# Mixture attention: expert masks read back from HBM by DMA in place of select matmuls

## The chip, the cores and the metric

The kernel runs on one core of a Trainium2 chip. The metric is the device time of one execution in microseconds (us), the median of several executions of the same program. The engines of the core are named as in the profile: PE (TensorE, matmuls), DVE (VectorE), ACT (ScalarE), POOL (GpSimd) and SP (SyncE, which only issues DMAs here). Line numbers such as L794 are lines of the kernel's file.

## The reference

The program is a small vision tower: 16 images of 96 x 96 become 38 tokens each of width 256 (608 tokens in all). Two layers follow, each an attention and a feed-forward part added to the stream. The change touches only the feed-forward part of the first layer, a mixture attention with 8 heads and 8 experts per head:

```python
def _L0_ffn_ref(x, w_q, w_k, w_gate, value_experts, output_experts):
    q, k = heads(x @ w_q), heads(x @ w_k)                 # 8 heads of 64
    gates = sigmoid(heads(x @ w_gate))                    # b h n e
    sel = argmax(gates, axis=-1)
    gm = one_hot(sel, EXPERTS) * gates
    values = einsum('bhne,ehdk,bnd->bhnk', gm, value_experts, x)
    attn = softmax(causal(einsum('bhid,bhjd->bhij', q * SCALE, k)))
    out = einsum('bhij,bhjk->bhik', attn, values)
    out = einsum('bhne,ehkd,bhnk->bhnd', gm, output_experts, out)
    return out.sum(axis=1)
```

So for every token and head exactly one expert is chosen (top 1 of 8), and the value and the output of a token pass through that expert's matrices only.

## The kernel before, in words

Features lie on the partitions, tokens on the free axis: a tile of 128 partitions holds a pair of heads (64 features each), and 608 tokens are worked on in two halves of 304 (`HT`). There are four pairs of heads, `c` = 0 to 3, and for each pair eight experts, `e`. The index `j` = 8 c + e numbers the 32 combinations.

No tokens are gathered. Every expert's values are computed for all tokens, and masks keep what was chosen. The mask `chosen[j]` is a tile of 128 x 608: row p is 1 for the tokens whose head (the first of the pair on partitions 0 to 63, the second on 64 to 127) chose expert e. It is used twice: by the predicated copy of `value(j)`, which writes the chosen tokens of an expert's values into `vt` (L1542; for e = 0 it is a plain copy, L1538), and eight steps later by `mask(c, e)` (L1571), which multiplies the attention's output, split into a high and a low part, by the mask before the matmuls of `through_expert(c, e)`. Eleven masks are held at a time (`MASKS`).

How a mask is made before the change: the gate's one-hot rows (64 of them: 2 heads x 4 pairs x 8 experts) are transposed by PE (L841), copied by ACT to `onehot_t` (64 x 608, bf16; L1217), and for each j and each half `choose(j)` multiplies them by a constant 0/1 matrix of 64 x 128 that repeats one row over 64 partitions (L794); ACT copies the result from PSUM into `chosen[j]` (L1201).

PSUM tiles that PE fills go through a ring of four banks (`RING`), in one fixed order written by `psum_order()`. Before PE opens tile n, it waits until the reader of tile n - 4 (ACT or DVE) has emptied that bank. In the loop over the experts of pair c + 1 the order in a step is: the scores of the next pair (`score1`, in the first four steps), the two `sel` tiles of `choose`, the two `val` tiles of `value`.

Matmuls in float32r are made precise by splitting: each operand is a high part and a low part, and three matmuls (L608, L609, L610) take the place of one. Weight pieces arrive by DMA from SP into three raw buffers (`RAW`), ACT writes the high part (`split`, L1094), POOL the low part (L1749), which increments `lo_done`; a raw buffer is free for the next piece when POOL is done. `SPLITS1` says in which step ACT splits which piece. SP's list was one loop over the 30 pieces: wait for `lo_done`, issue the load.

One step of the loop is, on PE: `through_expert(c, e)`, the scores of the next pair (e < 4), `choose`, `value`. On DVE: `mask(c, e + 2)`, the evacuation of the scores, the copies of `value`, softmax sums (`weights1`, L1527 to L1530). After the sixth step PE transposes the softmax weights of the next pair (`weights_transposed`, L803), which ACT has scaled (`weight1`, L1209) with DVE's sums, then the values (L812), then multiplies them (`weighted_values`, L826).

Of the kernel before, what the change touches and what calls it, by code (L numbers as in the profile page):

```python
# [70 lines left out]
def psum_order():  # L71
# [47 lines left out]
    def choose(j):  # L119
        if j < E0 * C1:  # L120
            for hf in halves:
                add("act", "sel", j, hf)
# [9 lines left out]
    for hf in halves:  # L132
        add("act", "onehot_t", hf)
# [99 lines left out]
MASKS = 11  # L233


def build(nc, io):
    with ExitStack() as ctx:
# [103 lines left out]
        prob1 = [by_group(cut(1216)) for _ in range(2)]  # L341
        prob1t = by_group(cut(1216))
# [46 lines left out]

        ring = [ctx.enter_context(nc.psum_tensor(f"ring{i}", [128, 512], F32)) for i in range(RING)]  # L390
# [10 lines left out]
        piece_loaded = [sem(f"piece_loaded{i}") for i in range(RAW)]  # L401
        mlp_loaded = [sem(f"mlp_loaded{i}") for i in range(6)]
# [84 lines left out]

        def part1(parts, i):
# [12 lines left out]
        def _(sp):  # L501
# [8 lines left out]
            for n, (_, width) in enumerate(PIECES):  # L510

                if n >= RAW:
                    sp.wait_ge(lo_done, n - RAW + 1)
                sp.dma_start(raw[:, n % RAW, 0:width],
                             io["pieces"][:, FIRST_AT[n]:FIRST_AT[n + 1]]).then_inc(piece_loaded[n % RAW], 16)
                if n == RAW - 1:
                    load("csb", csb_bits[:, :])
                elif n == 2 * RAW:

                    for name, dst in (("dora0", dora_w[0]), ("dora1", dora_w[1]), ("gate1", wgate1), ("k2", wk2),  # L520
                                      ("out2", wout2), ("choice", choice3)):
                        load(name, dst)
            for m in range(2 * E3):
# [18 lines left out]
        def _(pe):  # L542
# [245 lines left out]
            def choose(j):  # L788
                if j < E0 * C1:
                    c, e = j // E0, j % E0  # L790
                    sel = constb("select")[0:64, (e * C1 + c) * 128:(e * C1 + c + 1) * 128]
                    for hf in range(2):
                        p = open_tile("sel", j, hf)
                        mm(p[:, 0:HT], sel, onehot_t[0:64, hf * HT:(hf + 1) * HT],  # L794
                           start=True, stop=True).then_inc(tiles_filled, 1)
# [47 lines left out]
            pe.wait_ge(act_evac, evacuated("onehot_t", 1))  # L843
# [3 lines left out]
            for c in range(-1, C1):  # L847
                for e in range(E0):
# [5 lines left out]
                    if 0 <= c < C1 - 1 and e < 4:  # L854
                        score1(c + 1, e)
                    if c < C1 - 1 and e < E0 - 2:
                        choose(E0 * (c + 1) + e + 3)
# [8 lines left out]
                if c < C1 - 2:  # L866
                    if c >= 0:
                        project1(c + 2)
                    for e in range(2):
                        choose(E0 * (c + 2) + e + 1)  # L870
# [158 lines left out]
        def _(act):  # L1029
# [165 lines left out]
            def choose(j):  # L1195
                if j < E0 * C1:
                    if j >= MASKS:
                        act.wait_ge(masked, j - MASKS + 1)
                    for hf in range(2):
                        act.wait_ge(tiles_filled, filled("sel", j, hf))  # L1200
                        A(chosen[j % MASKS][:, hf * HT:(hf + 1) * HT], bank("sel", j, hf)[:, 0:HT],  # L1201
                          ACT.Copy).then_inc(act_evac, 1)
# [12 lines left out]
            for hf in range(2):  # L1215
                act.wait_ge(tiles_filled, filled("onehot_t", hf))
                A(onehot_t[0:64, hf * HT:(hf + 1) * HT], bank("onehot_t", hf)[0:64, 0:HT],  # L1217
                  ACT.Copy).then_inc(act_evac, 1)
# [3 lines left out]
            for c in range(-1, C1):  # L1222
                for e in range(E0):
                    if c < C1 - 1 and e < E0 - 2:
                        choose(E0 * (c + 1) + e + 3)
# [24 lines left out]
                if c < C1 - 2:  # L1250
                    if c >= 0:
                        project1(c + 2)
                    for e in range(2):
                        choose(E0 * (c + 2) + e + 1)
# [50 lines left out]
        def _(dve):  # L1305
# [225 lines left out]

            def value(j):
                for hf in range(2):
# [5 lines left out]
                    else:  # L1539
                        dve.wait_ge(act_evac, evacuated("sel", j, hf))  # L1540
# [23 lines left out]
            def mask(c, e):  # L1564
# [5 lines left out]
                dve.wait_ge(act_evac, evacuated("sel", i, 1))  # L1570
# [5 lines left out]
            value(0)  # L1576
# [375 lines left out]
```

## Time and profile before

| what | value |
|---|---|
| median of 3 runs | 513.0 us (512.96, 513.0, 521.06) |
| the profiled execution | 520.14 us, its span 518.1 us |
| mean granted TensorE clock of the profiled execution | 0.904 of full speed |
| busy in the span | PE 432.5 us, DVE 287.6 us, ACT 193.2 us, POOL 173.2 us |
| DMA | 30.30 MB moved, 58 GB/s over the span |
| mixture attention in the profile | roughly from 190 to 380 us |

The median is that of whole executions; the span of the profile runs from the first to the last instruction of one execution. A group of instructions in the profile gives the line, the engine, what is written and read, the count, the busy time and the mean duration, then the idle time of the engine before them and what ended it.

### The profile page before, as it was taken

The page shows a single profiled execution, that of the slowest core. Times are in us where ns is not written, and L with a number is a line of the kernel's source. Part 1 is how long each engine was busy: PE and PEld are TensorE (multiplying, and loading weights), DVE is VectorE, ACT ScalarE, POOL GpSimd, SP SyncE. Part 2 cuts the span into 40 slices and gives each one's busy share as a digit, 9 for nine tenths or more (in the row PEclk, how much of TensorE's full clock was granted, in tenths as well). Part 3 has the DMA queues.
Part 4 walks back from the last instruction along what each step waited for, and adds up shares of the span by engine and source line. Part 5 has one row for each costly group of instructions (what it writes and reads, how often), then busy time and mean ns, then how long its engine had stood idle before and what let it go on. Part 6 is the DMA issues. An engine that isn't in the chain of part 4 may idle for free.

```text
span 518.1 us, 8736 instructions
## 1 busy us (share of the span) xinstructions
PE 432.5 (83%) x3457; PEld 379.9 (73%) x3457; DVE 287.6 (56%) x525; ACT 193.2 (37%) x417; POOL 173.2 (33%) x171
## 2 busy tenths in 40 slices
PE   6899989987875579999989989996959558649997
PEld 4679888876765467878878879886947345549997
DVE  0574566576664466447866775686663944362111
ACT  2454643343542375642444354353023232203121
POOL 0169888688967330310230331230000310110000
PEclk9979989998996696899999999999898978559997
DMA  9624100001121100110121215111000000002811
GB/s 311 231 82 168 43 2 16 27 20 42 28 56 61 41 9 32 27 45 33 42 62 40 83 51 195 40 42 41 1 0 3 1 3 1 1 0 81 281 47 49
DMA packets 10840, 30.30 MB, mean 58 GB/s; under 512 B 1832, under 2 KB 3368, under 8 KB 10672
## 3 DMA queue, kind: packets, MB, share of 16 engines
q1 hardware_dynamic: 9216, 28.24, 17.3%
q10 hardware_dynamic: 1584, 1.50, 0.8%
q8 instruction: 28, 0.46, 0.4%
q14 instruction: 12, 0.10, 0.1%
HBM read 29.11 MB, written 0.62 MB: 57 GB/s over the span
## 4 chain that ended last, share of the span: by engine, by line
PE 61%; DVE 18%; POOL 10%; issue 6%; ACT 2%; DMA 1%; DVEq 0%; ACTq 0%; POOLq 0%
PE ring L608 8%; PE ring L609 6%; PE ring L610 6%; POOL act_hl L1763 4%; PE acc L608 4%; PE acc L609 3%; PE acc L610 3%; PE ring L588 3%; PE ring L1004 3%; PE ring L993 3%; PE ring L599 3%; POOL region_x L1792 3%; PE ring L758 2%; DVE region_x L1452 2%; PE ring L1023 2%
## 5 line engine op out<-in xcount | busy, mean ns | idle before, releaser
L1749 POOL TENSOR_TENSOR w_lo<-raw,w_hi 128x1024 fp32r<-128x1024 f32 (+1 forms) x30 | 70.0, 2339 | 144.6 <-ACT w_hi L1094 144.5
L608 PE MATMUL ring<-hn_hi,w_hi 128*128 128x304 f32 x256 | 86.3, 337 | 16.2 <-DVE region_x L1445 7.4
L609 PE MATMUL ring<-hn_lo,w_hi 128*128 128x304 f32 x256 | 80.1, 313 | 0.0
L610 PE MATMUL ring<-hn_hi,w_lo 128*128 128x304 f32 x256 | 79.7, 311 | 0.0
L608 PEld LDWEIGHTS ring<-hn_hi,w_hi 128*128 128x128 f32 x256 | 50.6, 198 | 27.6 <-DVE region_x L1445 8.6
L608 PE MATMUL acc<-act_hl,w_hi 128*128 128x304 f32 x160 | 52.4, 328 | 13.4 <-DVE act_hl L1469 10.7
L1571 DVE TENSOR_TENSOR act_hl<-region_x 128x1216 fp32r<-128x1216 f32 x32 | 53.2, 1674 | 1.9 <-PE acc L610 1.6
L609 PE MATMUL acc<-act_hl,w_hi 128*128 128x304 f32 x160 | 51.1, 320 | 0.0
L610 PEld LDWEIGHTS ring<-hn_hi,w_lo 128*128 128x128 f32 x256 | 50.8, 199 | 0.0
L610 PE MATMUL acc<-act_hl,w_lo 128*128 128x304 f32 x160 | 50.8, 318 | 0.0
L609 PEld LDWEIGHTS ring<-hn_lo,w_hi 128*128 128x128 f32 x256 | 50.7, 198 | 0.1
L1763 POOL TENSOR_TENSOR act_hl<-region_x,cst 114x456 fp32r<-114x456 f32 (+1 forms) x64 | 44.3, 726 | 6.9 <-PE ring L679 6.9
L1201 ACT ACTIVATE region_x<-ring 128x304 f32<-128x304 f32 x64 | 23.4, 424 | 56.0 <-PE ring L794 38.8
L608 PEld LDWEIGHTS acc<-act_hl,w_hi 128*128 128x128 f32 x160 | 32.6, 204 | 14.2 <-issue 14.0
L1542 DVE COPY_PREDICATED region_x<-region_x,ring 128x304 f32<-128x304 int32 x56 | 27.5, 501 | 20.3 <-PE ring L610 20.3
L1094 ACT ACTIVATE w_hi<-raw 128x1024 fp32r<-128x1024 f32 (+1 forms) x30 | 29.4, 991 | 9.4 <-PE acc L610 6.1
L609 PEld LDWEIGHTS acc<-act_hl,w_hi 128*128 128x128 f32 x160 | 32.8, 205 | 0.0
L610 PEld LDWEIGHTS acc<-act_hl,w_lo 128*128 128x128 f32 x160 | 32.8, 205 | 0.0
L1792 POOL TENSOR_TENSOR region_x<-region_x,minus_half 128x16 f32<-128x16 f32 x8 | 27.5, 3437 | 9.1 <-DVE region_x L1463 9.1
L1812 POOL TENSOR_TENSOR region_x<-region_x 128x320 f32<-128x320 f32 x8 | 5.8, 724 | 60.9 <-DVE region_x L1625 60.9
L1418 DVE SCALAR_TENSOR_TENSOR region_x<-region_x,ring 128x304 f32<-128x304 f32 x32 | 14.6, 469 | 11.3 <-ACT region_x L1133 11.1
L1452 DVE SCALAR_TENSOR_TENSOR region_x<-region_x 128x608 f32<-128x608 f32 x8 | 16.9, 2112 | 7.1 <-POOL region_x L1784 7.0
(212 smaller groups left out, 828.3 us busy)
## 6 DMA issues: line engine op xcount, KB each, us to landing
raw<-in_pieces SPq DMA_DIRECT2D x26, 512.0 KB, 3.6
region_x<-in_mlp SPq DMA_DIRECT2D x9, 512.0 KB, 4.9
raw<-in_mlp SPq DMA_DIRECT2D x7, 512.0 KB, 3.6
region_x<-in_patches SPq DMA_DIRECT2D x6, 288.0 KB, 5.3
csb<-in_csb SPq DMA_DIRECT2D x1, 1596.0 KB, 14.2
raw<-in_pieces SPq DMA_DIRECT2D x4, 256.0 KB, 2.6
region_x<-in_wlin ACTq DMA_DIRECT2D x6, 128.0 KB, 5.4
out_t<-region_x SPq DMA_DIRECT2D x4, 152.0 KB, 1.9
```

The lines of the kernel that those rows point to most:

```text
L588: last = mm(p[:, 0:rhs.shape[2]], w[:, kc, :], rhs[:, kc, :], start=(kc == 0), stop=(kc == KC - 1))
L608: mm(out, w[0][cols_w], x[0][cols_x], start=start, stop=False)
L609: mm(out, w[0][cols_w], x[1][cols_x], start=False, stop=False)
L610: return mm(out, w[1][cols_w], x[0][cols_x], start=False, stop=stop)
L1094: A(w_hi[:, n % SPLIT, 0:width], raw[:, n % RAW, 0:width], ACT.Copy).then_inc(hi_done, 1)
L1201: A(chosen[j % MASKS][:, hf * HT:(hf + 1) * HT], bank("sel", j, hf)[:, 0:HT], ACT.Copy).then_inc(act_evac, 1)
L1452: V.scalar_tensor_tensor(osb[l % 2], tanh_g[l % 3], 1.0, osb[l % 2], ALU.add, ALU.mult).then_inc(gn_gated, 1)
L1542: V.copy_predicated(vt[:, half], chosen[j % MASKS][:, half].bitcast(I32), data).then_inc(dve_evac, 1)
L1571: V.tensor_tensor(act_hl[:, :, o:o + T], gout_hl, chosen[i % MASKS].unsqueeze(1).to_broadcast([128, 2, T]), ALU.mult).then_inc(masked, 1)
L1749: G.tensor_tensor(w_lo[:, n % SPLIT, 0:width], raw[:, n % RAW, 0:width], w_hi[:, n % SPLIT, 0:width].bitcast(F32), ALU.subtract).then_inc( ...
L1763: last = G.tensor_tensor(out, take, upto, ALU.mult)
L1792: settle(G.tensor_tensor(gstd, gvar, minus_half[:, :], ALU.pow))
```

## The change

The select matmuls stay for the first four masks only. The transposed one-hot rows are now also copied by DVE, as float32, from PSUM to `onehot_rows` (the ring's reader of that tile becomes DVE; ACT's bf16 copy still feeds the first four masks). SP writes them to a scratch tensor in HBM, waits until they are there, and reads back each mask from the fifth on with two DMAs: one row of 608 float32, repeated over 64 partitions, for either head of the pair. Masks 4 to 10 are loaded at once after the store, masks 11 to 31 in the loop, each after the masking that frees its buffer (`masked`). The loads of masks stand in SP's list between the loads of weight pieces, which now follow the steps of `SPLITS1`. DVE waits for `chosen_loaded` where it waited for ACT's copy. `onehot_rows` lies where `prob1t` lies, so ACT waits for the store before it writes that.

```diff
+FROM_PE = 4
     for hf in halves:
-        add("act", "onehot_t", hf)
+        add("dve", "onehot_t", hf)
     for j in range(3):
         choose(j)
     value(1)
...
+            if c < 0 and e == 0:
+                choose(3)
             if c < C1 - 1 and e < E0 - 2:
-                choose(E0 * (c + 1) + e + 3)
                 value(E0 * (c + 1) + e + 2)
...
             for e in range(2):
-                choose(E0 * (c + 2) + e + 1)
                 value(E0 * (c + 2) + e)
...
+        def mask_loads(j):
+            return j // MASKS + (j % MASKS >= FROM_PE)
...
-            for n, (_, width) in enumerate(PIECES):
+            def load_piece(n):
+                width = PIECES[n][1]
                 if n >= RAW:
                     sp.wait_ge(lo_done, n - RAW + 1)
                 sp.dma_start(raw[:, n % RAW, 0:width], ...)
+            def load_mask(j):
+                c, e = j // E0, j % E0
+                if j >= MASKS:
+                    sp.wait_ge(masked, j - MASKS + 1)
+                for par in range(2):
+                    row = (2 * c + par) * E0 + e
+                    sp.dma_start(chosen[j % MASKS][64 * par:64 * par + 64, :],
+                                 onehot_hbm[row:row + 1, :].to_broadcast([64, T])).then_inc(chosen_loaded[j % MASKS], 16)
+            for n in range(16 + RAW):
+                load_piece(n)
...
+                if n == 15 + RAW - 1:
+                    sp.wait_ge(dve_evac, evacuated("onehot_t", 1))
+                    sp.dma_start(onehot_hbm[:, :], onehot_rows).then_inc(rows_written, 16)
+                    sp.wait_ge(rows_written, 16)
+                    for j in range(FROM_PE, MASKS):
+                        load_mask(j)
+            for c in range(-1, C1):
+                for e in range(E0):
+                    for n in SPLITS1[c].get(e, ()):
+                        if n + RAW < len(PIECES):
+                            load_piece(n + RAW)
+                    j = E0 * (c + 1) + e + 4
+                    if MASKS <= j < E0 * C1:
+                        load_mask(j)
...
# ACT
-                  ACT.Copy).then_inc(act_evac, 1)
+                  ACT.Copy).then_inc(onehot_bf_done, 1)
...
                         if c < 0:
                             project1(1)
+                            act.wait_ge(rows_written, 16)
...
# DVE
+            def mask_ready(j):
+                if j < FROM_PE:
+                    dve.wait_ge(act_evac, evacuated("sel", j, 1))
+                else:
+                    dve.wait_ge(chosen_loaded[j % MASKS], 32 * mask_loads(j))
...
             value(0)
+            for hf in range(2):
+                dve.wait_ge(tiles_filled, filled("onehot_t", hf))
+                dve.wait_ge(onehot_bf_done, hf + 1)
+                V.tensor_copy(onehot_rows[:, hf * HT:(hf + 1) * HT],
+                              bank("onehot_t", hf)[0:64, 0:HT]).then_inc(dve_evac, 1)
```

## Rows read from the trace of the kernel before

**Rows 1.** The page, parts 1 and 2: engines' busy us, TensorE clock by slice.

```profile
PE 432.5 (83%) x3457; PEld 379.9 (73%) x3457; DVE 287.6 (56%) x525; ACT 193.2 (37%) x417; POOL 173.2 (33%) x171
...
PEclk9979989998996696899999999999898978559997
```

**Rows 2.** Groups of instructions, 266 to 309.8 us: count, busy us, mean ns.

```profile
L1571 DVE TENSOR_TENSOR act_hl<-region_x 128x1216 fp32r<-128x1216 f32 x8 | 14.3, 1792 | 0.1
...
L1542 DVE COPY_PREDICATED region_x<-region_x,ring 128x304 f32<-128x304 int32 x14 | 6.8, 500 | 3.0 <-PE ring L610 3.0
...
L1527 DVE TENSOR_REDUCE region_x<-region_x 114x4 f32<-114x456 f32 (+1 forms) x4 | 1.8, 457 | 0.0
...
L794 PE MATMUL ring<-region_x,csb 64*128 64x304 bf16 x16 | 3.4, 293 | 0.0
```

**Rows 3.** Timeline, PE at a hand-over: start us, us, instruction; idle before.

```profile
266.01 1.19 PE L803 MATMUL ring<-cst,region_x 114*114 114x114 f32 x11 [1.77 <-ACT region_x L1209]
```

**Rows 4.** Line 794 on PE: ns min/median/max, first and last start us.

```profile
L794 PE MATMUL ring<-region_x,csb x64: 289/289/458, 203.6 to 345.0; 64*128 64x304 bf16 x64
```

**Rows 5.** Timeline, PE, value tiles with and without select matmuls between.

```profile
218.73 0.41 PE L608 MATMUL ring<-hn_hi,w_hi 128*128 128x304 f32 x1
...
220.95 0.41 PE L608 MATMUL ring<-hn_hi,w_hi 128*128 128x304 f32 x1
...
222.72 0.30 PE L608 MATMUL ring<-hn_hi,w_hi 128*128 128x304 f32 x1
...
224.39 0.30 PE L608 MATMUL ring<-hn_hi,w_hi 128*128 128x304 f32 x1
```

**Rows 6.** Timeline, PE, select matmuls behind a score tile.

```profile
281.69 0.42 PE L794 MATMUL ring<-region_x,csb 64*128 64x304 bf16 x2
282.04 0.41 PE L608 MATMUL ring<-hn_hi,w_hi 128*128 128x304 f32 x1
```

**Rows 7.** Timeline, PE, halves of value tiles that waited for DVE.

```profile
244.78 0.41 PE L608 MATMUL ring<-hn_hi,w_hi 128*128 128x304 f32 x1 [0.36 <-DVE region_x L1519]
...
342.17 0.41 PE L608 MATMUL ring<-hn_hi,w_hi 128*128 128x304 f32 x1 [1.25 <-DVE region_x L1519]
```

**Rows 8.** Timeline, ACT's one-hot copy, DVE's copy of value tile 4.

```profile
202.67 0.92 ACT L1217 ACTIVATE region_x<-ring 64x304 bf16<-64x304 f32 x2 [2.82 <-PE ring L841]
...
215.43 0.51 DVE L1542 COPY_PREDICATED region_x<-region_x,ring 128x304 f32<-128x304 int32 x1 [0.90 <-PE ring L610]
```

**Rows 9.** DMA: median us to landing; SP's issue; half a microsecond of a piece.

```profile
raw<-in_pieces SPq DMA_DIRECT2D x26, 512.0 KB, 3.6
...
out_t<-region_x SPq DMA_DIRECT2D x4, 152.0 KB, 1.9
...
L514 SPq DMA_DIRECT2D raw<-in_pieces x30: 327/328/468, 4.2 to 315.2; - x30
...
260.50:261.00 0.50, 0.50 (x4) 0.36 (x3) 0.47 (x3) 0.32 (x2) 0.00 (x0) 1.00 0.97 393
```

**Rows 10.** Timeline, DVE and POOL: fourth score, masks, POOL's split.

```profile
253.34 0.31 DVE L1519 TENSOR_TENSOR region_x<-ring,region_x 76x152 f32<-76x152 f32 x1
...
256.21 3.62 DVE L1571 TENSOR_TENSOR act_hl<-region_x 128x1216 fp32r<-128x1216 f32 x1
...
261.15 1.43 DVE L1571 TENSOR_TENSOR act_hl<-region_x 128x1216 fp32r<-128x1216 f32 x1
...
263.79 1.53 DVE L1530 TENSOR_TENSOR region_x<-region_x 76x2 f32<-76x2 f32 x1
...
256.16 2.38 POOL L1749 TENSOR_TENSOR w_lo<-raw,w_hi 128x1024 fp32r<-128x1024 f32 x1 [8.92 <-ACT w_hi L1094]
```

**Rows 11.** Timeline, PE, matmuls after long idle times.

```profile
166.72 0.59 PE L608 MATMUL acc<-act_hl,w_hi 128*128 128x304 f32 x1 [3.66 <-DVE act_hl L1469]
...
361.61 0.59 PE L608 MATMUL acc<-act_hl,w_hi 128*128 128x304 f32 x1 [2.69 <-DVE act_hl L1571]
...
367.72 0.30 PE L608 MATMUL acc<-act_hl,w_hi 128*128 128x304 f32 x1
```

More of the change, by code:

```diff
@@ L119, in choose @@
     def choose(j):
-        if j < E0 * C1:
-            for hf in halves:
-                add("act", "sel", j, hf)
+        for hf in halves:
+            add("act", "sel", j, hf)
     def value(j):
@@ L341, in build @@
         prob1 = [by_group(cut(1216)) for _ in range(2)]
+        onehot_rows = region_x[0:64, cut.at:cut.at + T]
         prob1t = by_group(cut(1216))
@@ L401, in build @@
         piece_loaded = [sem(f"piece_loaded{i}") for i in range(RAW)]
+        chosen_loaded = [sem(f"chosen_loaded{i}") for i in range(MASKS)]
+        rows_written = sem("rows_written")
+        onehot_bf_done = sem("onehot_bf_done")
         mlp_loaded = [sem(f"mlp_loaded{i}") for i in range(6)]
@@ L788, in choose @@
             def choose(j):
[L789 to L795, printed above, removed]
+                sel = constb("select")[0:64, j * C1 * 128:(j * C1 + 1) * 128]
+                for hf in range(2):
+                    p = open_tile("sel", j, hf)
+                    mm(p[:, 0:HT], sel, onehot_t[0:64, hf * HT:(hf + 1) * HT],
+                       start=True, stop=True).then_inc(tiles_filled, 1)
             def weights_transposed(c):
@@ L842, in _ @@
                 last.then_inc(tiles_filled, 1)
-            pe.wait_ge(act_evac, evacuated("onehot_t", 1))
+            pe.wait_ge(onehot_bf_done, 2)
             for j in range(3):
@@ L855, in _ @@
                         score1(c + 1, e)
+                    if c < 0 and e == 0:
+                        choose(3)
                     if c < C1 - 1 and e < E0 - 2:
-                        choose(E0 * (c + 1) + e + 3)
                         value(E0 * (c + 1) + e + 2)
@@ L1195, in choose @@
             def choose(j):
[L1196 to L1201, printed above, removed]
-                          ACT.Copy).then_inc(act_evac, 1)
+                for hf in range(2):
+                    act.wait_ge(tiles_filled, filled("sel", j, hf))
+                    A(chosen[j][:, hf * HT:(hf + 1) * HT], bank("sel", j, hf)[:, 0:HT],
+                      ACT.Copy).then_inc(act_evac, 1)
             def weight1(c, i):
@@ L1223, in _ @@
                 for e in range(E0):
-                    if c < C1 - 1 and e < E0 - 2:
-                        choose(E0 * (c + 1) + e + 3)
+                    if c < 0 and e == 0:
+                        choose(3)
                     if 0 <= c < C1 - 1 and e < 4:
@@ L1252, in _ @@
                         project1(c + 2)
-                    for e in range(2):
-                        choose(E0 * (c + 2) + e + 1)
             norm(2)
@@ L1576, in _ @@
             value(0)
+            for hf in range(2):
+                dve.wait_ge(tiles_filled, filled("onehot_t", hf))
+                dve.wait_ge(onehot_bf_done, hf + 1)
+                V.tensor_copy(onehot_rows[:, hf * HT:(hf + 1) * HT],
+                              bank("onehot_t", hf)[0:64, 0:HT]).then_inc(dve_evac, 1)
             for i in range(4):
```

7 lines of the change are left out of this document (3 added, 4 removed).

## The prediction

> **What bounds the kernel now.** I read the page first: TensorE is busy 432.5 of 518.1 us and no other engine comes near [rows 1]. Then I listed the instructions between two hand-overs of the mixture attention. A hand-over is the place where PE, having done the scores and values of the next pair of heads, transposes its weights (line 803); there are four, at about 226, 266, 310 and 354 us. In the stretch from 266 to 310 us the mask multiplication of line 1571 costs DVE 14.3 us, the predicated copies 6.8 us, and the 16 select matmuls are 3.4 us of PE's busy time [rows 2]. The timeline of PE, then that of DVE, ACT and POOL, show how they interlock: PE runs nearly without a gap through the steps (one expert each), and at each hand-over it stands still, 1.77 us at the one shown, until ACT has scaled the last weights [rows 3]. So PE sets the pace inside a stretch, and DVE's last softmax sums, with POOL's splitting of weights in their way, set its end. All 64 select matmuls lie between 203.6 and 345.0 us [rows 4]; nothing outside is touched.
>
> **Select matmuls removed.** Masks 4 to 31 lose their pair of matmuls, 28 pairs. A value projection of 12 matmuls starts 2.22 us after the one before it where a pair stands between (218.73 to 220.95), while 12 matmuls with nothing between take 1.67 us (222.72 to 224.39) [rows 5]. The pair costs 0.55 us, far more than the 0.25 us in which 2 x 304 columns stream at 2.4 GHz. Behind a score tile the pair starts at 281.69 and the projection at 282.04, so only 0.35 us goes, and less where it overlaps the scores [rows 6]; I take 0.30. Before the first hand-over go masks 4 to 8: 5 x 0.55 = 2.75 us. In the second stretch go 9 to 16, four plain and four behind scores: 3.4 us; in the third the same, 3.4 us; in the fourth 25 to 31: 3 x 0.55 + 4 x 0.30 = 2.85 us. Together 12.4 us.
>
> **PSUM ring.** With the select tiles in the ring of four banks, the second half of a projection reuses the bank of the same step's score, and PE waits for DVE to empty it: 0.36 us at 244.78, 1.25 us at 342.17, each with 0.1 us for the restart [rows 7]. Without select tiles that bank was emptied a step earlier. The four or so waits of a stretch come to 1.6 us, in the fourth 2.4: 5.6 us in all. If PE alone set the time, the gain would be 12.4 + 5.6 = 18.0 us, which is the upper end. ACT loses 56 copies that nobody waits for once the selects are gone: nothing.
>
> **One-hot rows, once.** DVE gets two 64 x 304 copies, about 0.5 us each like its other 304-wide ones, behind the first value tile; what follows them on DVE, the first softmax sums, is needed only at the hand-over. ACT's own copy ends at 203.6 us [rows 8], so DVE's end near 204.2, the store is issued then, and lands 1.9 us later if it costs what the output's 152 KB stores do [rows 9]. Mask 4 is issued at about 206.3 and lands near 209; value tile 4 reaches DVE at 215.4 now [rows 8], 214.3 then. Hidden by 5 us; masks 5 to 10 follow at about 1 us each against 1.67 us of use. Cost nothing; if a mask took 5 us, mask 7 would come some 6 us too late.
>
> **Mask transfers from 11 on.** Mask j may be loaded once the masking 11 before it is done, three steps ahead. SP issues a DMA in 0.33 us and moves 393 GB/s [rows 9], so 304 KB take 0.8 us. But SP is in order, and in four slots that matter the mask stands behind a weight piece that waits until POOL has split an earlier one: masks 13 and 15 (second stretch), 20 and 23 (third). Take 15. DVE ends the fourth score at 253.65; ACT's exponential, weights and split follow, then POOL's split, done at 258.54: 4.9 us [rows 10]. The piece lands 3.6 us after its issue [rows 9], the mask's two DMAs behind it 0.8 to 1.0 us later: 9.4 us after that score. DVE, from the same score, has before value tile 15: two copies 0.95, sums (a reduction and two small ones) 1.0, mask 1.43, copies 0.95, small sums 0.65, mask 1.43, 6.4 us in all [rows 2, 10], and 0.6 to 1.1 us of lock, for a mask multiplication that meets POOL's split takes 3.62 us in place of 1.43 [rows 10]. So the mask is about 2 us late. Today DVE needs 8.9 us there, waiting for PE; that slack goes with the selects. Queued behind DVE's wait are the copies and the last softmax sums, which ACT, and then PE at the hand-over, wait for.
>
> A rule of the Trainium skill speaks against the change here. Its page "SBUF — State Buffer", section "Door 1: The DMA port swizzle", says that a transfer into 64 partitions reaches only 8 of the 16 ports. By its 435 GB/s for all ports a mask would take an estimated 1.4 us and land 0.6 us later, and the sum would lose about 1.2 us. No row here shows a transfer into 64 partitions.
>
> **The sum.** First stretch: 2.75 us, all kept. In the second, PE could save 3.4 + 1.6 = 5.0 us. The fourth score ends about 3.05 us earlier (pairs 9 to 14, 2.3, and half of the ring's waits, 0.75, for DVE is then close to its own limit). With every mask in time DVE needs 7.1 us from there to tile 15 in place of 8.9 us, so the hand-over comes 3.05 + 1.8 = 4.85 us earlier. With mask 15 late it is 9.4 in place of 8.9 us, 3.05 - 0.5 = 2.55 us; some 0.45 us comes back, as POOL's next split, which stretches the last small multiplication of the sums to 1.53 us today [rows 10], is partly over by then: 3.0 us. The same walk through the third stretch gives 4.3 us, and 2.4 us with mask 20 late by another 1 us and mask 23 behind it. In the fourth no piece is left to load and no mask is late; DVE, held up by three splits, allows 3.9 of 5.2 us. That is 2.75 + 3.0 + 2.4 + 3.9 = 12.0 us. But PE then idles longer: at the second hand-over 1.77 + 5.0 - 3.0 = 3.8 us, at the third 1.77 + 5.0 - 2.4 = 4.4 us. After an idle of 3.66 us at 166.72, and even of 2.69 us at 361.61, the matmuls came at the half clock, 1.2 in place of 2.4 GHz; after the latter 24 of them took 6.1 us, where 24 x 0.139 = 3.3 us is the full rate [rows 11]. One such fall costs up to 2.8 us; between nothing and that I take 2.0, since some of the slow work lies beside the waits for DVE and ACT that follow a hand-over. Two falls: 4.0 us. What is left is 8.0 us.
>
> The profiled execution took 520.14 us (span 518.1 and 2.0 around it), 7 us above the median of 513.0; one of the three runs took 521.06. The gain is taken off either: 512.1 for a run like the profiled one, **505.0 us** for the median, 1.6% less.
>
> **The rivals.**
> *Masks in time.* If pieces land sooner behind an earlier split, or PE holds DVE up more than I reckon, no mask is late, the idle stays near 2 us and the clock up: 2.75 + 4.85 + 4.3 + 3.9 = 15.8 us, 497.2 us. For it: the lateness is 2 us in a chain of 9. Against: the chain is made of measured rows. Chance 0.20.
> *Late, but the clock stays up.* The gain is 12.0 us: 501.0. For it: the two idles stand only just above 3.66 us. Against: I saw no longer one without a fall. Chance 0.22.
> *Slow broadcasts, the slower end.* All 16 DMA engines read one row of 2,432 bytes over and over; no row of the trace shows that, and it can't be excluded that it goes slower than distinct rows. The masks 4 to 31 have from 206.3 to about 351.7 us today, 145 us; ten pieces of 512 KB and two of 256 KB take some 14 us of that, which leaves 131 / 28 = 4.7 us a mask. Above that the transfers set the time: at 5.5 us the masks end at 206.3 + 154 + 14 = 374 us, 23 us late, 536 us. For it: nothing measured; against: 304 KB at the piece's rate is 0.8 us, a factor of six. Chance 0.11.
> *Given back entirely.* The masks are late by 4 to 5 us at each hand-over, as a mask behind a piece costs a landing of its own (1.9 us) and each fall the full 2.8 us: 12.0 - 4 - 5.6 = 2.4 us, 510.6. This is also what is left if DVE turns out the bound in every step. Chance 0.07.
> The forecast itself: 0.40.
>
> **Numbers.** About 2% is what a measurement of this kernel tells from no change, its own runs being 1.6% apart; 2% is 502.7 us. Below lie the masks in time (0.20) and most of the late ones without a fall (0.17): 0.37. Above 523.3 lie nearly all slow broadcasts: 0.10. Within: 0.53. The range from 497 to 513 us takes in the forecast, the falls at nothing and at 2.8 us, both cases that are faster and the one that gives all back; the slow broadcasts stay outside.
>
> **What would show it.** Right: eight matmuls left at the select line; 12-matmul projections 1.67 us apart in the first stretch, and the first hand-over 2.75 us earlier; DVE's predicated copies of tiles 15 and 23 waiting 1 to 3 us for a DMA, with the mask issued just behind a piece; PE idle over 3 us at the second and third hand-over with a granted clock of 0.5 after it, and no DMA wait in the fourth stretch. Wrong: mask transfers that take over 2 us each, waits for masks in the first stretch, DVE idle for PE only, or a third stretch that is shorter by 4 us and more.

## The result and the profile after

The changed kernel takes 510.89 us (median of 20 executions, 507.38 to 516.43), beside 515.93 us for the kernel before on the same chips: a ratio of 0.990 with a 95% interval of 0.987 to 0.993. A second set of 12 executions gave 0.990 (0.987 to 0.994). So it is 1.0% faster, where 1.6% was forecast. The forecast of 505.0 us misses 510.89 by 5.9: 2.9 us of that are the base, since 513.0 us was a median of three and twenty executions of the kernel before lie between 512.7 and 521.2, and 3.0 us are the gain, 5.0 in place of 8.0. The time lies within the range of 497 to 513.

The page of the changed kernel (profiled execution 508.56 us, span 506.5) begins so; the rows of before are [rows 1].

```profile
PE 419.7 (83%) x3401; PEld 377.9 (75%) x3401; DVE 280.6 (55%) x527; ACT 174.2 (34%) x361; POOL 175.9 (35%) x171
...
PEclk9979989999998687699989997999998959669996
```

PE has 12.8 us less to do than in [rows 1], and the clock's row has new dips in the mixture attention, the 8 and the 7 in the slices from 253 and 304 us. The 56 removed matmuls are gone: line 829 has 8 left. The timeline of PE at the second and third hand-over, which answers to [rows 3] (line 803 is 838 now):

```profile
261.59 0.60 PE L838 MATMUL ring<-cst,region_x 114*114 114x114 f32 x4 [4.48 <-ACT region_x L1241]
...
306.12 0.63 PE L838 MATMUL ring<-cst,region_x 114*114 114x114 f32 x2 [5.23 <-ACT region_x L1241]
```

PE stands still for 4.48 and 5.23 us (forecast 3.8 and 4.4). The windows of those places (columns: PE, PEld, DVE, ACT, POOL busy, granted clock, DMA share, GB/s) show the clock at its half level, 1.2 GHz, for some of the time behind either:

```profile
255.00:260.00 5.00, 2.11 (x16) 1.86 (x14) 1.30 (x3) 0.99 (x2) 2.36 (x1) 1.00 0.86 246
260.00:265.00 5.00, 3.41 (x20) 3.37 (x21) 1.49 (x6) 3.03 (x6) 0.02 (x1) 0.71 0.51 160
300.00:305.00 5.00, 0.88 (x7) 0.63 (x5) 1.36 (x4) 0.58 (x1) 2.34 (x1) 0.80 0.92 270
305.00:310.00 5.00, 3.88 (x21) 3.83 (x22) 1.07 (x5) 3.03 (x6) 0.07 (x1) 0.51 0.63 188
```

DVE's timeline shows what the hand-overs wait for; the first line is the end of the fourth score of the second stretch, the third a mask multiplication, the others are the four predicated copies that found no mask, in order tiles 13, 15, 20 and 23:

```profile
247.85 0.31 DVE L1550 TENSOR_TENSOR region_x<-ring,region_x 76x152 f32<-76x152 f32 x1
248.93 0.89 DVE L1579 COPY_PREDICATED region_x<-region_x,ring 128x304 f32<-128x304 int32 x2 [0.77 <-DMA region_x<-onehot_rows]
...
250.68 1.42 DVE L1608 TENSOR_TENSOR act_hl<-region_x 128x1216 fp32r<-128x1216 f32 x1
...
259.43 0.88 DVE L1579 COPY_PREDICATED region_x<-region_x,ring 128x304 f32<-128x304 int32 x2 [3.70 <-issue]
...
289.88 0.88 DVE L1579 COPY_PREDICATED region_x<-region_x,ring 128x304 f32<-128x304 int32 x2 [2.51 <-DMA region_x<-onehot_rows]
...
303.96 0.88 DVE L1579 COPY_PREDICATED region_x<-region_x,ring 128x304 f32<-128x304 int32 x2 [3.64 <-issue]
```

"Issue" in the second and fourth means that the profile has no event for the end of the wait; their tiles and the step before were long there (PE goes on to its next work behind tile 15 at 255.28 us), so that only the DMA is left. Now SP's timeline, then POOL's, at tile 15:

```profile
254.40 0.33 SPq L525 DMA_DIRECT2D raw<-in_pieces  x1
254.78 2.36 SPq L534 DMA_DIRECT2D region_x<-onehot_rows  x4
...
250.69 3.69 POOL L1791 TENSOR_TENSOR w_lo<-raw,w_hi 128x1024 fp32r<-128x1024 f32 x1 [6.96 <-ACT w_hi L1129]
```

The weight piece is issued 0.02 us after POOL's split ends (250.69 + 3.69 = 254.38), the two DMAs of mask 15 right behind it, and the mask is used 5.03 us after the piece's issue. The mask loads as a group (ns of one issue, minimum, median, maximum; then us to landing):

```profile
L534 SPq DMA_DIRECT2D region_x<-onehot_rows x56: 444/596/883, 206.8 to 331.6; - x56
...
DMA to landing us min/median/max: 2.4/3.4/5.0
```

The stretches between hand-overs, from those starts and the ones at 223.53 and 347.57 us: 38.06, 44.53 and 41.45 us, before 39.95, 43.78 and 44.09. The third is longer than before, 44.53 beside 43.78, although 16 matmuls are gone from it. The first hand-over comes 2.5 us sooner than the 226.06 us of before (forecast 2.75), but a second profile of the changed kernel has it at 221.02 us, so one profile does not settle this.

### The profile page after: what moved, and what is told of

It is laid out like the page before. It is cut to its first block, busy times and chain, and to the rows that moved or that the text cites. A ratio compares the mean times of both kernels' runs of the same rounds, so it can differ in the third digit from the quotient of the medians.

```text
span 506.5 us, 8609 instructions
## 1 busy us (share of the span) xinstructions
PE 419.7 (83%) x3401; PEld 377.9 (75%) x3401; DVE 280.6 (55%) x527; ACT 174.2 (34%) x361; POOL 175.9 (35%) x171
## 4 chain that ended last, share of the span: by engine, by line
PE 60%; DVE 16%; POOL 10%; issue 7%; ACT 3%; DMA 2%; SPq 0%; DVEq 0%; ACTq 0%; POOLq 0%
PE ring L645 7%; PE ring L646 6%; PE ring L647 6%; PE ring L1039 3%; PE ring L1028 3%; PE ring L625 3%; POOL act_hl L1805 3%; PE ring L636 3%; PE acc L645 3%; POOL w_lo L1791 3%; PE acc L646 3%; PE acc L647 3%; POOL region_x L1834 2%; DVE region_x L1483 2%; PE ring L1058 2%
## 5 line engine op out<-in xcount | busy, mean ns | idle before, releaser
L1791 POOL TENSOR_TENSOR w_lo<-raw,w_hi 128x1024 fp32r<-128x1024 f32 (+1 forms) x30 | 72.6, 2424 | 136.3 <-ACT w_hi L1129 136.2
L645 PE MATMUL ring<-hn_hi,w_hi 128*128 128x304 f32 x256 | 83.7, 327 | 12.8 <-DVE region_x L1476 7.5
L645 PE MATMUL acc<-act_hl,w_hi 128*128 128x304 f32 x160 | 51.6, 323 | 13.4 <-DVE act_hl L1500 10.7
L646 PE MATMUL acc<-act_hl,w_hi 128*128 128x304 f32 x160 | 50.2, 314 | 0.0
L1608 DVE TENSOR_TENSOR act_hl<-region_x 128x1216 fp32r<-128x1216 f32 x32 | 44.8, 1418 | 0.3
L645 PEld LDWEIGHTS acc<-act_hl,w_hi 128*128 128x128 f32 x160 | 31.8, 199 | 14.2 <-issue 14.0
L646 PEld LDWEIGHTS acc<-act_hl,w_hi 128*128 128x128 f32 x160 | 32.0, 200 | 0.0
L1228 ACT ACTIVATE region_x<-region_x 114x456 f32<-114x456 f32 (+1 forms) x16 | 7.3, 458 | 56.4 <-DVE region_x L1550 56.4
L1241 ACT ACTIVATE region_x<-region_x 114x114 f32<-114x114 f32 (+1 forms) x48 | 14.4, 369 | 19.1 <-DVE region_x L1561 19.1
```

Of the source, the lines that this page charges most:

```text
L645: mm(out, w[0][cols_w], x[0][cols_x], start=start, stop=False)
L646: mm(out, w[0][cols_w], x[1][cols_x], start=False, stop=False)
L1608: V.tensor_tensor(act_hl[:, :, o:o + T], gout_hl, chosen[i % MASKS].unsqueeze(1).to_broadcast([128, 2, T]), ALU.mult).then_inc(masked, 1)
L1791: G.tensor_tensor(w_lo[:, n % SPLIT, 0:width], raw[:, n % RAW, 0:width], w_hi[:, n % SPLIT, 0:width].bitcast(F32), ALU.subtract).then_inc( ...
```

## The experiments

My theory after these traces: the gain that the forecast's rival "Masks in time" reckoned with is there, and the order of SP's queue gives it away, through four late masks and the half clock behind the hand-overs that they delay. Rivals: DVE and POOL set the hand-overs whatever the masks do; the masks are late for another reason than the order; only the clock is lost; the removed matmuls were worth less than reckoned. All ratios are to the kernel before, run on the same chip.

**No reloads.** In SP's loop the loads of masks 11 to 31 are dropped, and DVE waits for mask j % 11.

```
-                    j = E0 * (c + 1) + e + 4
-                    if MASKS <= j < E0 * C1:
-                        load_mask(j)
```

> Masks 11 to 31 are not loaded again: the eleven masks of the first pass are used over, so the expert choices are wrong and only the time counts. Store and first seven loads stay. Late masks (mine): the waits of VectorE for masks 13, 15, 20 and 23 (0.8, 3.7, 2.5 and 3.6 us) vanish, PE's idle at the second and third hand-over goes from 4.5 and 5.2 us to about 2 us, the granted clock stays up there, and the time is 497 to 501 us. Rival, VectorE is the bound in any case (its own work and the lock with GpSimd): hand-overs move by under 1 us each, 508.5 to 511 us.

Measured: 498.12 us, ratio 0.963 (0.958 to 0.968). PE's idle at the second, third and fourth hand-over is 1.53, 1.52 and 2.01 us; the stretches are 35.12, 39.20 and 39.68 us. The rival "DVE is the bound anyway" falls.

**Masks first.** The same three lines stand ahead of the piece, nothing else is changed.

```
+                    j = E0 * (c + 1) + e + 4
+                    if MASKS <= j < E0 * C1:
+                        load_mask(j)
                     for n in SPLITS1[c].get(e, ()):
                         if n + RAW < len(PIECES):
                             load_piece(n + RAW)
```

> In each step SyncE issues the mask ahead of the weight piece. Late masks, and the order in the queue as the reason: masks 13 and 15, 20 and 23 arrive in time or under 1 us late, hand-overs as without reloads, 498 to 503 us. Rival, the masks are late for another reason (their buffer comes free late, the issue costs too much): the waits stay at 2 us and more and the time within 2 us of 510.9.

Measured: 500.21 us, ratio 0.967 (0.962 to 0.972), the full output with all 56 loads. Its second and third hand-over on PE, then the fourth score, a mask multiplication and tile 15 on DVE, then POOL's split:

```profile
258.60 0.60 PE L838 MATMUL ring<-cst,region_x 114*114 114x114 f32 x4 [1.52 <-ACT region_x L1241]
...
297.81 0.60 PE L838 MATMUL ring<-cst,region_x 114*114 114x114 f32 x4 [1.53 <-ACT region_x L1241]
...
247.81 0.31 DVE L1550 TENSOR_TENSOR region_x<-ring,region_x 76x152 f32<-76x152 f32 x1
...
250.15 1.43 DVE L1608 TENSOR_TENSOR act_hl<-region_x 128x1216 fp32r<-128x1216 f32 x1
...
255.10 0.88 DVE L1579 COPY_PREDICATED region_x<-region_x,ring 128x304 f32<-128x304 int32 x2
...
250.64 3.18 POOL L1791 TENSOR_TENSOR w_lo<-raw,w_hi 128x1024 fp32r<-128x1024 f32 x1 [6.95 <-ACT w_hi L1129]
```

No copy waits for a DMA any more; tile 15 comes 6.98 us after the fourth score in place of 11.27, and the stretches are 35.11, 39.21 and 39.68 us, those of the run without reloads to 0.01 us. So the order alone, three lines of SP's program, costs the changed kernel 10.7 us by the medians, some 12 by the two ratios (0.990 and 0.967).

**One pair of heads first.** The order is changed in the steps with c == 0 only.

```
+                    j = E0 * (c + 1) + e + 4
+                    if c == 0 and MASKS <= j:
+                        load_mask(j)
                     for n in SPLITS1[c].get(e, ()):
                         if n + RAW < len(PIECES):
                             load_piece(n + RAW)
-                    j = E0 * (c + 1) + e + 4
-                    if MASKS <= j < E0 * C1:
+                    if c != 0 and MASKS <= j < E0 * C1:
                         load_mask(j)
```

> The mask is issued ahead of the piece only in the steps of the first pair of heads (masks 12 to 19, of which 13 and 15 were late); 20 and 23 stay behind their pieces. By the stretches of the traces (second 38.1 against 35.1 us, third 44.5 against 39.2, fourth 41.5 against 39.7) the second stretch gives 2.9 us, its fall of the clock included, and 7.1 us stay lost: 505 to 508 us. Rival, one late hand-over costs as much as two, since the delay is absorbed later: 500 to 502, or 510 if the third is the only one that counts.

Measured: 505.59 us, ratio 0.980 (0.975 to 0.985): each stretch has half of the loss, 5.3 and 5.4 us. Its third hand-over on PE:

```profile
302.01 0.63 PE L840 MATMUL ring<-cst,region_x 114*114 114x114 f32 x2 [6.37 <-ACT region_x L1243]
```

**All but mask 23.** The same with another condition, so that mask 23 and later ones stay behind the pieces.

```
-                    if c == 0 and MASKS <= j:
+                    if j < 23 and MASKS <= j:
                         load_mask(j)
...
-                    if c != 0 and MASKS <= j < E0 * C1:
+                    if j >= 23 and j < E0 * C1:
                         load_mask(j)
```

> The mask goes ahead of the piece in all steps but from mask 23 on; 13, 15 and 20 are then in time, 23 stays behind its piece. The runs with all and with only the first pair of heads in time lie at 500.2 and 505.6 us. My walk gave 0.6 of the 1.9 us of the third stretch to mask 20: then 23 alone leaves 503.5 to 505. Rival, mask 20's wait (2.5 us, which moves the fourth score) is most of it: 501 to 502.5.

Measured: 503.78 us, ratio 0.972 (0.966 to 0.977); PE's idle at the third hand-over is 4.22 us. Of the third stretch's 5.4 us mask 23 makes some 3.6 and mask 20 some 1.8. The third stretches of the traces, 41.89 us here and 44.16 with one pair of heads first beside 39.21, divide it 2.7 to 2.3. The runs are 499 to 505 us, so either division is rough.

**Clock kept.** The changed kernel with matmuls into the bank that the transposes then overwrite, at the second and third hand-over.

```
+                    if i == 0:
+                        for _ in range(28 if c in (1, 2) else 0):
+                            mm(p[:, 0:HT], constb("select")[0:64, 0:128], onehot_t[0:64, 0:HT], start=True, stop=True)
+                        pe.wait_ge(prob1_done, 4 * c + 4)
```

> 28 matmuls of 304 columns, some 3.9 us at the full clock, are put ahead of the weight transposes at the second and third hand-over, into the bank that the transposes then overwrite; masks stay late. If an idle PE costs the clock: granted clock 0.9 and more behind both hand-overs, two falls of 2.0 to 2.8 us saved, 505.5 to 507 us. Rival, the fall costs nothing because VectorE and ScalarE are awaited there: within 1 us of 510.9, or later by what the added matmuls overrun.

Measured: 509.36 us, ratio 0.985 (0.980 to 0.990). The windows behind its hand-overs:

```profile
260.00:265.00 5.00, 5.00 (x52) 4.74 (x50) 2.03 (x5) 2.67 (x7) 2.37 (x1) 1.00 0.43 118
300.00:305.00 5.00, 3.97 (x36) 3.63 (x35) 1.45 (x5) 2.85 (x6) 0.79 (x1) 1.00 0.67 199
305.00:310.00 5.00, 5.00 (x51) 4.92 (x49) 2.38 (x3) 2.34 (x6) 1.58 (x1) 1.00 0.36 105
```

The clock stays up, and the last norm of the mixture, line 611, starts 5.1 us sooner than in the changed kernel (that one's row is the second):

```profile
364.80 1.01 PE L611 MATMUL ring<-h,cst 128*128 128x304 f32 x3 [0.99 <-issue]
```

```profile
369.92 1.26 PE L611 MATMUL ring<-h,cst 128*128 128x304 f32 x4 [0.99 <-issue]
```

Of these 5.1 us, 2.0 lie ahead of the first hand-over (221.52 beside 223.53 us), where the two kernels do the same. From the first hand-over to the norm it takes 143.3 us, the changed kernel 146.4: 3.1 us less. And from there to the end of the span it takes 505.8 - 364.8 = 141.0 us, the changed kernel 506.5 - 369.9 = 136.6. So this and the changed kernel were run once more, side by side.

> The changed kernel once more, for a second profile and as the pair of the next run on the same chip: 508 to 513 us. If the fall of the clock at the hand-overs is a steady part of its time, the granted clock is again under 0.85 behind the second and third; if it is chance, only sometimes.

> The 28 added matmuls at the second and third hand-over once more. If the clock there costs what the one pair of traces showed (second to fourth stretch and the rest up to the last norm 5 us shorter): 4 to 5 us under the changed kernel run beside it. If what is saved there is lost again behind the fourth hand-over and in the next stages (as the first profile showed: 4.4 us longer from the norm on): 0 to 2 us.

Measured: 511.18 us for the changed kernel, ratio 0.990 (0.987 to 0.994), granted clock 0.61 to 0.67 behind both hand-overs again; 508.15 us with the added matmuls, ratio 0.985 (0.980 to 0.990), clock 1.00 behind the second hand-over, 0.66 at the third. By the medians the two pairs give 1.5 and 3.0 us for the clock, by the ratios 2.6 and 2.7. The last norm of the second pair, first in the changed kernel:

```profile
371.14 1.26 PE L611 MATMUL ring<-h,cst 128*128 128x304 f32 x4 [0.99 <-issue]
```

```profile
365.16 1.26 PE L611 MATMUL ring<-h,cst 128*128 128x304 f32 x4 [0.99 <-issue]
```

From the first hand-over (221.02 and 220.90 us) that is 150.1 and 144.3 us: 5.9 us less with the added matmuls, after 3.1 in the first pair. The times from the last norm to the end are 136.8 and 139.2 us: in both pairs part of what is saved at the hand-overs is lost in the stages behind. Why, and whether the added matmuls cause it, is open, for the other kernels' traces have 135.3 to 139.2 us there. In both kernels the clock drops there, at differing places; its mean from the norm on is 0.83 and 0.82 in the changed kernel, 0.79 and 0.81 with the added matmuls.

**A pause by itself.** Masks first, and 14 small copies on ACT ahead of its last weights before the second and third hand-over; the second run adds the 28 matmuls.

```
+                if i == 3 and c in (1, 2):
+                    for k in range(14):
+                        A(held[:, c - 1, k, :], const("after")[:, 0:16], ACT.Copy)
```

> Masks first, and ScalarE makes 14 small copies (some 3 us) ahead of its last weights before the second and third hand-over: PE's idle there goes from 1.5 to some 4.5 us with no mask late. If an idle of that length costs the clock as I said (2.0 us each): 500.2 + 6 + 4 = 510. Rival, only the idle counts: 506, less where slack takes it.

> As the run before, with the 28 matmuls of 304 columns in the idle of both hand-overs. If the clock costs: granted clock 1.00 behind both, some 4 us under the run before, 506. Rival: the same as the run before, within 1 us.

Measured: 505.21 us, ratio 0.980 (0.976 to 0.985), and 508.53 us, ratio 0.982 (0.976 to 0.989). The pause came out half as long as meant; PE's idle and the windows behind, without the added matmuls:

```profile
261.44 0.83 PE L839 MATMUL ring<-cst,region_x 114*114 114x114 f32 x4 [3.01 <-ACT region_x L1245]
...
303.75 0.51 PE L839 MATMUL ring<-cst,region_x 114*114 114x114 f32 x3 [3.00 <-ACT region_x L1245]
```

```profile
260.00:265.00 5.00, 3.56 (x20) 3.50 (x21) 0.57 (x1) 3.81 (x15) 0.00 (x0) 0.67 0.40 120
...
305.00:310.00 5.00, 5.00 (x52) 4.74 (x50) 2.06 (x5) 2.69 (x7) 2.37 (x1) 1.00 0.15 42
```

Two pauses of the same 3.0 us: behind the first the clock is at 0.67, behind the second at 1.00. The idle grew by 1.5 us at each, 3.0 us, and the time by 5.0; the missing 2.0 us fit one fall. The stretches say it more closely, beside those of masks first: the second is longer by 1.48 us (36.59), the pause alone; the third by 3.10 us (42.31), the pause and a fall of 1.6 us; the fourth, behind the pause without a fall, is the same 39.68 us. The other run missed its forecast of 506 and decides nothing: 28 matmuls take 3.9 us, more than the pause, and its executions spread from 502.7 to 510.3 us. In the profiled one, the 502.7, the clock is 1.00 behind both hand-overs.

**Masks first, short idles filled.** Ten matmuls in place of 28, at three hand-overs.

> Masks first, and ten matmuls of 304 columns (1.4 us) ahead of the weight transposes of the second, third and fourth hand-over, where PE is idle for 1.5, 1.5 and 2.0 us. If those short idles still cost clock (0.79 at 340 to 345 us): no half clock behind the fourth hand-over, 498 to 500 us. Rival, with masks in time the clock is not at stake there: within 1 us of 500.2, or later by an overrun.

Measured: 498.94 us, ratio 0.966 (0.961 to 0.970): not told apart from masks first (0.967). Windows behind the fourth hand-over, of masks first (from 337.49 us) and then of this run (from 336.59 us):

```profile
337.00:342.00 5.00, 4.51 (x28) 4.46 (x28) 1.02 (x2) 1.73 (x5) 0.00 (x0) 0.67 0.01 5
```

```profile
336.00:341.00 5.00, 4.41 (x48) 4.23 (x49) 1.02 (x2) 1.83 (x5) 0.00 (x0) 1.00 0.00 1
...
344.00:349.00 5.00, 4.68 (x23) 4.71 (x23) 5.00 (x5) 0.00 (x0) 0.00 (x0) 0.66 0.01 3
```

Masks first has a fall of the clock there, behind an idle of 2.01 us. The ten matmuls take it away from this place, but it comes some 8 us later instead, and from the fourth hand-over to the last norm both take 23.9 us: nothing is won.

**The removed matmuls alone.** Masks first, and masks 5 to 31 get back a pair of matmuls, written into the bank of the value projection, which overwrites it: no PSUM tile, no copy and no wait of their own. First one ahead of each half, then both ahead of the first half; the diff is the second's, the first has one matmul under `if j > FROM_PE`.

```
                     p = open_tile("val", j, hf)
+                    if hf == 0 and j > FROM_PE:
+                        for _ in range(2):
+                            mm(p[:, 0:HT], constb("select")[0:64, 0:128], onehot_t[0:64, 0:HT], start=True, stop=True)
```

> Masks first, and masks 5 to 31 get back two matmuls of 304 columns on PE ahead of the value projection, into the bank of that projection, which it overwrites: the time of the select matmuls without their PSUM tiles, copies and waits. By my price for a pair (0.55 us plain, 0.30 behind a score): 11.9 us, 512 us. If only their columns count (2 x 304 at 2.4 GHz, 0.25 us): 6.8 us, 507. Rival, VectorE is the bound within the steps once masks are in time: under 4 us, 500 to 504.

> As in the run with a select matmul ahead of each half of a value projection, but with both ahead of its first half, as the kernel before has them: there a pair cost 0.85 us of PE (217.00 to 219.52 us, where 12 matmuls alone take 1.67), here it should cost the 0.55 us of the kernel before. Masks first. By my price for a pair: 11.9 us over 500.2, 512, and the 4 us that are then missing to the kernel before (516) are its waits for PSUM tiles. Rival, these waits are worth nothing: 515 to 517. Rival, VectorE hides much of the pairs: 504 to 508.

Measured: 515.75 us, ratio 1.000 (0.997 to 1.004), for the first, and 508.61 us, ratio 0.982 (0.977 to 0.987), for the second. The first was badly built, as PE's timeline shows, two projections apart, once for it and once for the second:

```profile
217.00 0.30 PE L820 MATMUL ring<-region_x,csb 64*128 64x304 bf16 x1
...
219.52 0.30 PE L820 MATMUL ring<-region_x,csb 64*128 64x304 bf16 x1
```

```profile
217.20 0.43 PE L821 MATMUL ring<-region_x,csb 64*128 64x304 bf16 x2
...
219.42 0.43 PE L821 MATMUL ring<-region_x,csb 64*128 64x304 bf16 x2
```

A projection starts 2.52 us after the one before with a matmul ahead of each half, 2.22 with both ahead of the first, exactly the 2.22 of [rows 5]. A lone bf16 matmul among the others costs (2.52 - 1.67) / 2 = 0.43 us, two in a row 0.55: a matmul alone costs nearly as much as a pair, so it is not the columns that are dear. So the second run counts: the matmuls are worth 8.4 us over masks first, not 11.9. What is left to the kernel before, 8 us (508.6 to some 516.5; 9 by the ratio on the same chip), goes with their PSUM tiles, ACT's copies and the waits on them, by subtraction: no run parts these. The two parts are not quite additive, for with the pairs back PE idles less at the hand-overs, 0.45 us at the second in place of 1.52:

```profile
261.44 1.26 PE L842 MATMUL ring<-cst,region_x 114*114 114x114 f32 x12 [0.45 <-ACT region_x L1245]
```

So a part of the pairs' time only fills what masks first leaves idle: the second to fourth stretch are longer by 1.4, 1.6 and 1.3 us, where the pairs were priced at 3.4, 3.4 and 2.85.

**One DMA for a mask.** In the changed kernel, one DMA over 128 partitions in the place of two over 64.

```
-                for par in range(2): ...
+                row = 2 * c * E0 + e
+                sp.dma_start(chosen[j % MASKS][:, :],
+                             onehot_hbm[row:row + E0 + 1:E0, :].unsqueeze(1).to_broadcast([2, 64, T])
+                             ).then_inc(chosen_loaded[j % MASKS], 16)
```

> The two DMAs of a mask become one over 128 partitions. If SyncE's issue (0.59 us each) is a part of the lateness: each late mask lands 0.6 to 1 us sooner, the waits of VectorE shrink by that, 508.5 to 510 us. If the 64 partitions of a transfer cost it ports (an estimated 1.4 against 0.7 us by the Trainium skill, page SBUF - State Buffer, section Door 1: The DMA port swizzle): the median from issue to landing falls from 3.4 to about 2.8 us. Rival, neither matters: 3.4 us and 510.9.

Measured: 569.62 us, ratio 1.100 (1.094 to 1.106), which neither theory had. A window in which nothing but masks is moved:

```profile
225.00:230.00 5.00, 2.13 (x9) 1.79 (x9) 0.88 (x2) 0.00 (x0) 0.00 (x0) 0.50 0.13 51
```

A DMA share of 0.13 is two engines of 16, and 304 KB at 51 GB/s are 6.1 us, above the 4.7 us a mask from which the prediction said that transfers set the time. Two is also the outermost size of the pattern that is read, which the next run tested, on top of masks first:

```
-                                 onehot_hbm[row:row + 1, :].to_broadcast([64, T])
+                                 onehot_hbm[row:row + 1, :].to_broadcast([4, T]).unsqueeze(1).to_broadcast([4, 16, T])
```

> Masks first, and each half of a mask is written as 4 groups of 16 partitions instead of 64 partitions. If a DMA is spread over the 16 engines by its outermost dimension (the 304 KB DMA with 2 outermost groups moved 51 GB/s at a DMA share of 0.13, two engines of 16): share near 0.25 and about 100 GB/s while a mask is under way alone, median landing 4 us and more in place of 3.6, a mask in some 3 us, and a time of 500 to 506 us, since a step of 4 us still holds it. Rival, the 128 partitions or the size made that DMA slow: landing 3.6 us and time as with masks first, 500 us.

Measured: 501.22 us, one execution. Two windows in which only masks are moved, for 4 groups of 16 and then for masks first with 64 rows:

```profile
211.00:213.00 2.00, 2.00 (x10) 2.00 (x10) 0.78 (x2) 0.00 (x0) 0.00 (x0) 0.50 0.26 96
215.00:217.00 2.00, 2.00 (x17) 2.00 (x16) 1.35 (x3) 1.55 (x3) 0.86 (x1) 1.00 0.26 93
```

```profile
211.00:213.00 2.00, 2.00 (x11) 2.00 (x11) 0.64 (x2) 0.00 (x0) 0.00 (x0) 0.64 0.93 251
215.00:217.00 2.00, 2.00 (x17) 2.00 (x16) 1.05 (x3) 0.30 (x2) 2.00 (x1) 1.00 0.91 235
```

The outermost size decides: 2, 4 and 64 rows give shares of 0.13, 0.26 and 0.92. The Trainium skill has the rule, on its page "DMA: Bandwidth & Descriptors", section "Why a DMA increments its semaphore by 16 and not by 1": a DMA is spread over as many engines, up to 16, as divide the slowest dimension of both its access patterns. These shares agree with it.

## Why the prediction was right and wrong

**Right: what is removed, as a sum.** With every mask in time I had the second to fourth stretch shorter by 4.85, 4.3 and 3.9 us and a total of 15.8. Masks first gives 4.84, 4.57 and 4.41 us. As a whole it gives 3.3% or 17 us, at a base of 516 us. Inside the sum two terms stood wrong against each other: the matmuls themselves brought 8.4 us in place of some 12, and what hangs on their PSUM tiles 8 to 9 in place of 5.6 less what DVE keeps back. That the sum is so close is in part luck.

**Right: where it is lost.** Masks 13, 15, 20 and 23, no other, though 15 and 23 kept DVE waiting 3.70 and 3.64 us in place of 1 to 3; no wait for a mask in the first stretch or the fourth; both hand-overs with an idle of over 3 us and the clock at its half level behind them. Slow broadcasts did not happen: 304 KB move at 235 to 251 GB/s, 1.3 us a mask. That is more than the 0.8 us that I took from a piece's rate, and near the 1.4 us estimated from the Trainium skill's page "SBUF — State Buffer", section "Door 1: The DMA port swizzle"; whether the 64 partitions are the cause no run shows, as none had all 16 engines write 128 partitions from such a row.

**Wrong: the size of what is given back.** The step that failed is the price of the late masks in the sum: 15.8 to 12.0 us for their lateness, another 4.0 for the falls of the clock, 7.8 us together. The runs show 10.7 (510.89 to 500.21). Lateness is the term that was mis-sized. Where the added matmuls keep the clock up for the most part, the way from the first hand-over to the last norm is still 5.4 and 6.4 us longer than with masks first (143.3 and 144.3 beside 137.9), and the whole time 8 to 9 us (509.36 and 508.15 beside 500.21), where I had 3.8. The clock's term of 4.0 was of about the right size within the mixture: the falls cost 3.1 and 5.9 us up to the norm, and the one fall by itself 1.6 where I had 2.0. Over the whole run only 1.5 and 3.0 us of it are seen, since some is lost again behind the norm; why is open.

**Where the lateness comes from.** "Mask 15 about 2 us late" was 9.4 us for the chain of the mask less 7.1 for DVE's own work. DVE's part was right, 6.98 us with masks first, but by luck: the lock fell there on a small multiplication (0.81 us in place of 0.16) and not on the mask multiplication. And of the 8.9 us of before, which I read as waiting for PE, the wait for PE is 0.78 us; 2.2 are the lock. The chain took 11.27: 6.22 from the fourth score to the end of POOL's split, where I had 4.9, and 5.03 from the piece's issue to the mask, where I had 4.4 to 4.6. So the mask was 4.3 us late. The larger part of the miss, 1.3 us, is POOL's split of 3.69 us against 2.38 in [rows 10]. I had charged DVE for the lock between its mask multiplication and POOL's split, since the kernel before showed it there; in the changed kernel DVE starts its multiplication (250.68) first, by 0.01 us, and POOL is the one that is stretched, in the chain that the mask hangs on. With masks first the two overlap for 0.94 us in place of 1.41 (250.15 + 1.43 beside POOL's start at 250.64), and the split takes 3.18 us. The order is a near thing, and one trace shows the other one: in the first run of the kept clock POOL starts first, by 0.07 us. The fourth score, the mask multiplication and tile 15 on DVE, then POOL's split:

```profile
245.85 0.31 DVE L1554 TENSOR_TENSOR region_x<-ring,region_x 76x152 f32<-76x152 f32 x1
...
248.75 3.61 DVE L1612 TENSOR_TENSOR act_hl<-region_x 128x1216 fp32r<-128x1216 f32 x1
...
256.38 0.88 DVE L1583 COPY_PREDICATED region_x<-region_x,ring 128x304 f32<-128x304 int32 x2 [1.27 <-DMA region_x<-onehot_rows]
...
248.68 2.40 POOL L1795 TENSOR_TENSOR w_lo<-raw,w_hi 128x1024 fp32r<-128x1024 f32 x1 [6.95 <-ACT w_hi L1133]
```

There the split ends 4.92 us after the fourth score, as I had forecast, tile 15 comes after 10.22 us, and DVE waits 1.27 us for its mask in place of 3.70. So a part of the 3.1 us of the first pair is this order's and not the clock's; how large a part no run shows. The rest of the miss in the changed kernel is the mask's own landing: an issue takes 0.60 us, not the 0.33 of a piece, and the transfer 1.3 us, not 0.8. In the third stretch mask 20 held DVE up by 2.51 us, where I had 1, and tile 23 started another 3.64 us late from there: 5.4 us in all, where I had 1.9 and a fall of 2.0.

**The rivals.** "Masks in time" had the right price for a kernel that was not the one made; "Late, but the clock stays up" is what the added matmuls make for the most part, and it is 508 to 509 us, not 501 (503.9 from the measured base). What spoke against it, that no longer idle went without a fall, overlooked one of 4.51 us at the very start of the trace of before, with the clock at 1.00 behind it; "Given back entirely" named the right terms, lateness of 4 to 5 us behind a piece, and 510.6 us is near the measured 510.89, but from a base that was 2.9 us too low: its 2.4 us of gain were 5.0.

## What to carry to other kernels

When a matmul's work is moved to DMA, look at what the new transfer stands behind in its queue: an in-order queue that also carries loads that wait for a slow engine makes everything behind them late, and issuing what is ready and soon needed first was worth twice the change itself. When one engine gets faster, recompute who meets whom at a shared lock in the new order, and charge the chain that the new wait hangs on, not the engine that paid before. For a repeated row, put a large dimension outermost and read the DMA share of the window: it tells how many engines take part.

## What the runs showed of the hardware

Issuing a DMA from SP costs by its form: 0.33 us for a weight piece, 0.60 us (0.44 to 0.88) for a row repeated over 64 partitions. A DMA with 2 outermost rows moves 51 GB/s and one with 4 moves 93 to 96, on 2 and 4 engines by the DMA share; 64 rows reach 235 to 251 GB/s, less than the 393 GB/s of a piece at a share of 0.97 [rows 9]. One bf16 matmul between two groups of fp32 ones costs about 0.43 us, a pair 0.55. DVE's mask multiplication (1.4 us) and POOL's split (2.4 us) hold each other up, and 0.01 to 0.07 us decide which: the one that started first kept its time, the other took 3.6 to 3.7 us. And an idle of PE of 3.0 us was followed by the half clock once and by the full clock once in the same execution, so that a forecast can give such a fall a chance, not a certainty.
